# A decoder layer on one core: second state buffers, a final norm that begins before the last experts, a new step order, and one comparison of squares

## What was changed

`ST` and `cv` are doubled by batch parity; `inputs` waits for the retention of two batches before. On ScalarE the four `inputs` go to the front of the step, between the raw rows; on VectorE the rows of `retained` are spread over the step, the last of them ahead of `later_states` and of the last `head_out`. TensorE's order changes too. The sparse count compares the squares that ScalarE makes (now kept in fp32), and the maximum's residuals have the other sign, so that the first is an addition. The final loads wait for 30 experts; statistics and norm of all rows then run during the last two. Scatters of expert 30 wait until these loads have landed. The rows that the last two experts touched are gathered again, normalized again and scattered to the output (`redone`, once for each of the two).

```diff
-        ST = room.take(C, T)
-        cv = room.take(C, T)
+        ST = [room.take(C, T) for _ in range(2)]
+        cv = [room.take(C, T) for _ in range(2)]
...
-            sp.wait_ge(st_y, 32 * NE)
+            sp.wait_ge(st_y, 32 * (NE - 2))
             for b in range(NB):
                 src = acc_d[0:NTOK].rearrange("(n a p) d -> n p a d", a=TB, p=P)[b]
                 sp.dma_start(fin[b], src).then_inc(ld_f[b], 16)
             for b in range(NB):
-                sp.wait_ge(*fi_v.at("out", Batch(0, b)))
+                sp.wait_ge(*fi_a.at("out", Batch(0, b)))
...
             # TensorE's step
                 if s:
                     broadcast_decay(n - 1, 1)
+                    scores(n - 1, 2)
                     values(n - 1, 1)
                     broadcast_max(n - 1, 6)
                 if a:
                     queries(n, (0, 1, 2, 3))
-                if s:
-                    scores(n - 1, 2)
...
                 if s:
                     broadcast_decay(n - 1, 2)
-                    values(n - 1, 2)
-                    broadcast_decay(n - 1, 3)
+                    scores(n - 1, 3)
                 if a:
                     gates_sum(n)
-                if s:
-                    scores(n - 1, 3)
                 if r:
                     router_hidden(n - 2, 0)
+                if s:
+                    broadcast_decay(n - 1, 3)
+                if r:
                     router_stats(n - 2, a)
                     router_hidden(n - 2, 1)
                     router_hidden_stats(n - 2)
+                if s:
+                    values(n - 1, 2)
                 if a:
                     gate_columns(n)
-                if s:
-                    values(n - 1, 3)
+                    broadcast_max(n, 0)
+                    scores(n, 0)
                 if r:
                     router_logits(n - 2)
-                if a:
-                    broadcast_max(n, 0)
-                    scores(n, 0)
+                if s:
+                    values(n - 1, 3)
+                if a:
                     broadcast_max(n, 1)
                     state(n)
...
             # ScalarE's inputs and step
-                    act.wait_ge(*re_t.at(f"w{TB - 1}", b - 1))
+                    act.wait_ge(*re_t.at(f"w{TB - 1}", b - 2))
...
                 if s:
                     decays(n - 1, 2)
+                if x1:
+                    inputs(n + 1, 0)
                 if a:
                     raw_rows(n, 0)
                 if s:
                     decays(n - 1, 3)
+                if x1:
+                    inputs(n + 1, 1)
                 if a:
                     raw_rows(n, 1)
+                if x1:
+                    inputs(n + 1, 2)
+                if a:
                     raw_rows(n, 2)
+                if x1:
+                    inputs(n + 1, 3)
...
                 if a:
+                    gates_5(n)
                     gates_f(n)
-                    gates_5(n)
+                    decays(n, 0)
                     gates_g(n)
-                if x1:
-                    inputs(n + 1, 3)
...
             # VectorE
-                dve.scalar_tensor_tensor(g_r[0:NH], g_m[0:NH], -1.0, bfs[b.slot][0:NH], ALU.mult, ALU.subtract)\
-                    .then_inc(ga_v("r1"), 1)
+                dve.tensor_tensor(g_r[0:NH], g_m[0:NH], bfs[b.slot][0:NH], ALU.add).then_inc(ga_v("r1"), 1)
...
+            def router_sparse(b):
+
+                dve.wait_ge(*n3_a.at("sq", b))
+                dve.wait_ge(*ro_v.at("stats", b - 1))
                 for tb in range(TB):
-                    m = dve.scalar_tensor_tensor(junk[:, tb, :], x2[b.slot][:, tb, :], SPARSE, junk[:, tb, :], ALU.is_lt,
-                                                 ALU.mult, accum_out=nz[:, tb:tb + 1])
+                    m = dve.tensor_scalar(sqr[tb], sqr[tb], SPARSE_SQ, None, ALU.is_lt, ALU.add,
+                                          accum_out=nz[:, tb:tb + 1])
                 m.then_inc(ro_v("cnt"), 1)
...
+                x1 = x1 and not first          # in step 0 retained(1, c) stands between the norm's statistics
+                if x1:
+                    state_scan(n + 1, 0)
                 if s:
                     weigh(n - 1, 2)
                     head_out(n - 1, 1)
+                if x1:
+                    taps(n + 1, 0)
+                if s:
                     scale_queries(n - 1, 2)
+                    weigh(n - 1, 3)
                 if x1:
-                    retained(n + 1, 0)
-                if s:
-                    head_out(n - 1, 2)
-                    scale_queries(n - 1, 3)
-                    weigh(n - 1, 3)
+                    retained(n + 1, 1)
                 if a:
                     gates_2(n)
                     gates_3(n)
+                if s:
+                    scale_queries(n - 1, 3)
+                if a:
                     gates_4(n)
                 if x1:
-                    retained(n + 1, 1)
+                    state_scan(n + 1, 2)
+                if s:
+                    head_out(n - 1, 2)
+                if x1:
+                    taps(n + 1, 2)
                 if a:
                     gates_f(n)
                     weigh_values(n)
                     gates_g(n)
                 if x1:
-                    retained(n + 1, 2)
+                    retained(n + 1, 3)
+                if a:
+                    later_states(n)
                 if s:
                     head_out(n - 1, 3)
-                if x1:
-                    retained(n + 1, 3)
                 if r:
                     softmax_1(n - 2)
                 if a:
                     weigh(n, 0)
-                    later_states(n)
...
             for c in range(C):
                 retained(b0, c)
-                if c == 0:
+                if c == 2:
                     dve.wait_ge(ld_c, 16 * NCONST)
...
             # VectorE's part in expert(e): rows_out(e - 1) at j == 0 instead of j == 1, and
+                    if last and j < J:
+                        statistics(2 * j + 16, 2)
+                if isinstance(e.t, int) and e.off == NE - 2:
+                    redone_rows()
+                    statistics(0, 16)
+                if last:
+                    redone_statistics(0)
+                    redone_out(0)
...
             # GpSimd, behind the loop of experts
+            for n in range(4):
+                shifts(n)
+            scatter_columns(next_last)
+            for n in range(NB):
+                pool.wait_ge(ld_f[n], 16)
+            pool.wait_ge(*yr_v.at("y1", next_last))
+            hold(pool)
+            for k in range(2):
+                scatter_rows(next_last, k)
+            for n in range(4, 6):
+                shifts(n)
+            pool.wait_ge(*fq_v.at("rows", b0))
+            redone_gather(0)
+            for n in range(6, NB):
+                shifts(n)
+            redone_root(0)
+            scatter_columns(last_one)
+            pool.wait_ge(ld_r[0], 32)
+            hold(pool)
+            for k in range(2):
+                pool.wait_ge(*yr_v.at(f"y{k}", last_one))
+                scatter_rows(last_one, k)
+            redone_gather(1)
+            redone_scatter(0)
+            redone_root(1)
+            redone_scatter(1)
```

More of the change, by code:

```diff
@@ L48 @@
 MASKED = -1e30
+SPARSE_SQ = 9.99999996004197e-13
 R_AT = TB * GROW
[L50 removed]
+LN_EPS, CELL_EPS, A_SCALE = 1e-5, 1e-6, 0.05
 MAXBIT = 29
@@ L233, in decoder_kernel @@
         wgv = hg[:, 0, 0:C * 32].rearrange("p (c g) -> p c g", c=C)
[L234 to L235 removed]
+        stT = gpart
         zeros = room.take(2 * D)
         g_at = room.used
[L238 removed]
+        g_ig_rl, g_cs_ab, g_m, g_r = (room.take(T) for _ in range(4))
+        g_ig, g_rl = g_ig_rl[0:NH], g_ig_rl[32:GATE]
+        g_cs, g_ab = g_cs_ab[0:NH], g_cs_ab[32:GATE]
         g_m0 = room.take(T, dt=BF16)
@@ L391, in decoder_kernel @@
         yy = [room3.take(D + P) for _ in range(2)]
[L392 to L396, removed]
+        fin = [room3.take(TB, D) for _ in range(NB)]
+        fx = [room3.take(2, D) for _ in range(2)]
+        ln_st = [room3.take(TB, 6) for _ in range(NB)]
+        ln_mv = [room3.take(TB, 2) for _ in range(NB)]
+        ln_rs = [room3.take(TB) for _ in range(NB)]
+        ln_nb = [room3.take(TB) for _ in range(NB)]
+        fx_st = [room3.take(2, 6) for _ in range(2)]
+        fx_mv = [room3.take(2, 2) for _ in range(2)]
+        fx_rs = [room3.take(2) for _ in range(2)]
+        fx_f = room3.take(4)
+        fx_i = room3.take(4, dt=I32)
         Ub = bank[0:2]
@@ L433, in decoder_kernel @@
         st_f = sem("st_fin")
-        fb_v = steps("finstats_vector", ["bn", "aggr"], 2)
-        fi_v = steps("fin_vector", ["out"], 2)
-        fi_p = steps("fin_pool", ["eps", "rstd"], 2)
+        fb_v = steps("finstats_vector", ["bn", "aggr"], 0)
+        fi_p = steps("fin_pool", ["eps", "minus", "rstd", "shift"], 0)
+        fi_a = steps("fin_scalar", ["out"], 0)
```

(125 more changed lines are left out.)

118 lines of the change are left out of this document (53 added, 65 removed).

## The program it belongs to

```python
# 1: a decaying state, a projection, and a convolution of 5 taps along the rows
s = a * s + (1.0 - a) * xt                    # for each row, a = sigmoid(decay_logit)
y = S @ W.T + b + conv(x)
x = layernorm(x + y)
# 2: an mLSTM cell of 8 heads: gates, decayed scores, normalizer, head outputs, norm
C = qk * exp(log_D - max_log_D)
normalizer = maximum(abs(C.sum(-1)), exp(-max_log_D))
h = einsum('hst,htd->hsd', C / (normalizer + EPS), vh)
x = layernorm(x + layernorm(h) * ln_scale)
# 3: a router that also sees six statistics of the row, 32 experts, 160 rows each
sp = (abs(x) < 1e-06).mean(-1)                # one of the six statistics
...
idx = argsort(-score, axis=0)[:cap].T         # the rows of each expert, cap = 160
ye = einsum('ecj,eoj->eco', silu(gate) * upv, w_down)
out = zeros.at[idx].add(w * ye) + adapters
x = layernorm(x + out)
```

## Baseline

| what | time |
| --- | --- |
| median of the runs | 1846.84 us |
| the profiled execution, its span | 1846.76 us, 1844.9 us |
| pipeline, selection, experts, final norm (from the stretches used below) | about 685, 75, 1036, 49 us |
| busy in the span: TensorE, VectorE, ScalarE, GpSimd | 1525.6, 780.8, 466.0, 293.1 us |
| the sparse count, first pass (L1325), of one tile, 32 tiles | 422 ns |
| the sparse count, second pass (L1330), and its accumulator read | 686 and 82 ns |
| first residual of the maximum (L1299) and a subtraction of that shape (L1295) | 1200 and 682 ns |
| issue of one gather (L1815), of one scatter (L1827) on GpSimd | 1011 and 1599 ns |

### Profiler output for the unedited kernel

The page is one execution under the profiler, slowest core; times in us unless marked ns, Lnnn a source line. Parts: engine busy times, 40 slices in busy tenths (PEclk is TensorE's granted clock), DMA queues, the critical chain, the costliest instruction groups (busy, mean ns, idle before and its releaser), DMA issues.

```text
span 1844.9 us, 28642 instructions
## 1 busy us (share of the span) xinstructions
PE 1525.6 (83%) x11076; PEld 1163.4 (63%) x11076; DVE 780.8 (42%) x1829; ACT 466.0 (25%) x1133; POOL 293.1 (16%) x373
## 2 busy tenths in 40 slices
PE   3487888988988741179999999999999999999970
PEld 1255555555555520167878888888888888888860
DVE  5548889898896759931111111111111111111118
ACT  1544745746647330010101010101010101111100
POOL 2001111111111210011212121212121212121112
PEclk9697898987989765579999999999999999999995
DMA  5022132130321117017676767676767677777519
GB/s 148 1 69 69 46 115 69 47 115 14 101 46 47 46 46 307 0 45 283 219 288 222 284 219 285 221 284 225 278 228 276 227 276 234 269 237 267 182 23 356
DMA packets 91742, 309.71 MB, mean 168 GB/s; under 512 B 42326, under 2 KB 46428, under 8 KB 82332
## 3 DMA queue, kind: packets, MB, share of 16 engines
q1 hardware_dynamic: 78876, 287.87, 41.6%
q0 software_dynamic: 12800, 20.98, 7.0%
HBM read 272.52 MB, written 36.31 MB: 167 GB/s over the span
## 4 chain that ended last, share of the span: by engine, by line
PE 72%; DVE 14%; ACT 7%; issue 5%; DMA 1%; POOL 1%; SPq 0%; POOLq 0%; DVEq 0%; ACTq 0%
PE bank L854 34%; PE banks L866 14%; PE bank L568 6%; PE banks L869 4%; PE bank L704 3%; DVE arena L1165 2%; DVE arena L1532 2%; PE banks L658 2%; PE banks L642 1%; PE bank L570 1%; ACT arena L1000 1%; DVE arena L1665 1%; ACT arena L911 1%; DVE arena L1159 1%; ACT arena L926 1%
## 5 line engine op out<-in xcount | busy, mean ns | idle before, releaser
L854 PE MATMUL bank<-arena 128*128 128x160 f32 x4608 | 636.4, 300 | 0.7 <-issue 0.7
L854 PEld LDWEIGHTS bank<-arena 128*128 128x128 f32 x4608 | 628.7, 190 | 7.3 <-issue 7.3
L1648 DVE TENSOR_TENSOR arena<-arena,bank 128x160 f32<-128x160 f32 x256 | 82.2, 321 | 798.0 <-ACT arena L1124 798.0
L1124 ACT ACTIVATE arena<-bank 128x160 f32<-128x160 f32 x288 | 87.6, 304 | 855.6 <-PE bank L854 855.6
L866 PE MATMUL banks<-arena 128*128 128x512 f32 x576 | 255.6, 598 | 9.1 <-DVE arena L1650 9.1
L1827 POOL DMA_INDIRECT acc_rows<-arena,keep x64 | 102.3, 1599 | 777.1 <-DVE arena L1638 767.3
L866 PEld LDWEIGHTS banks<-arena 128*128 128x128 f32 x576 | 106.8, 190 | 139.0 <-issue 132.8
L568 PE MATMUL bank<-arena 128*128 128x512 f32 x256 | 133.3, 669 | 58.8 <-DVE arena L1165 58.8
L568 PEld LDWEIGHTS bank<-arena 128*128 128x128 f32 x256 | 53.2, 215 | 122.4 <-issue 87.0
L1165 DVE SCALAR_TENSOR_TENSOR arena<-arena 128x512 f32<-128x512 f32 x128 | 95.8, 748 | 3.4
L1000 ACT ACTIVATE arena<-bank,arena 128x128 f32<-128x128 f32 x256 | 72.9, 372 | 46.2 <-PE bank L543 46.2
(11 more groups left out here) (236 smaller groups left out, 1635.7 us busy)
## 6 DMA issues: line engine op xcount, KB each, us to landing
arena<-in_wup SPq DMA_DIRECT2D x32, 4096.0 KB, 12.5
arena<-in_wdn SPq DMA_DIRECT2D x32, 2048.0 KB
arena<-in_aup SPq DMA_DIRECT2D x32, 512.0 KB, 11.6
arena<-in_xT SPq DMA_DIRECT2D x8, 1024.0 KB, 5.3
arena<-in_kT SPq DMA_DIRECT2D x8, 1024.0 KB, 7.4
arena<-in_v SPq DMA_DIRECT2D x32, 256.0 KB, 7.6
x_rows<-arena SPq DMA_DIRECT2D x8, 1024.0 KB, 4.4
acc_rows<-arena SPq DMA_DIRECT2D x8, 1024.0 KB, 6.9
```

Source lines behind the costliest of these rows:

```text
L854: m = pe.matmul(u[:, g * CAP:(g + 1) * CAP], w, xeT[:, c, :], start=(c == 0), stop=(c == C - 1))
L1124: act.activation(sg[k], Ub[k][:, 0:CAP], ACT.Silu).then_inc(up_a(f"silu{j}"), 1)
L1648: dve.tensor_tensor(hact[:, j, :], sg[k], u, ALU.mult).then_inc(up_v(f"mul{j}"), 1)
```

## Timing with the edit

Run time went down by 5.0%.

The changed kernel takes 1754.93 us (median of four runs, 1753.6 to 1756.21), 92 us less than the kernel before (1846.91 us, now the median of four runs): ratio 0.9501, 95% interval 0.9485 to 0.9518.

A forecast was written before the change was run, and what follows sets the result against it. VectorE (64.8 of a 74.2 us step) and TensorE (63.4 us), waiting for each other in turn, were taken as the bound. Savings of 24 (steps), 5 (start), 2 (drain) and 33 us (tail) sum to 64: 1782 us, range 1763 to 1801.

The forecast's parts named there:

- The failed step: Steady batch steps: TensorE's 63 us and VectorE's remaining 62 us, in fixed orders, give back part of the saving, leaving 4 us.
- this term: Six steady steps of the batch pipeline: 4 us saved in each, 24 us in all.
- The count: Router's sparse count on VectorE: one pass over four tiles for two takes some 2.4 us off VectorE.
- The start: Start of the batch pipeline: constants no longer hold the second scan, some 5 us saved.
- the drain: End of the batch pipeline, from the last batch's retention to the selection: 2 us saved.
- The tail: After the last scatter: the final norm moves under the last two experts, about 15 us remain of 49, 33 us saved.
- The way to a slower kernel: Batch steps: ScalarE, waiting for x, stalls TensorE 6 us in each of eight; about 1862 us; slower at 0.03.
- TensorE's clock: Retention matmuls after TensorE's wait: the granted clock costs 1.6 to 3 us a step; rival from the experiments, no chance given.

## Afterwards

### Why the prediction was wrong

The direction was right; the size was not. The kernel fell by 92 us to 1754.9 us, where 64 us and 1763 us at the lowest had been forecast.

**The main cause.** Half of the gain, 45 us, is six steps of the batch pipeline, from batch 1 to batch 7: 438.9 us before, 393.9 after. In the kernel before, VectorE and TensorE waited for each other in turn: TensorE for the last taps of the next batch (4.3 us a step), then VectorE for what stands behind the retention matmuls on TensorE, the broadcast of the decays above all (3.1 us a step). Now the last row of scan and taps is made ahead of the later states and of the last head output; TensorE mostly finds it ready (0.8 us a step), and VectorE's waits fell from 8.1 to 2.2 us a step. With only these rows put one place later on VectorE, in the otherwise changed kernel, TensorE waits 9.2 us at the turn of a step, where it goes on to the next batch; the six steps take 436.8 us and the kernel 1799.6 us. A second cause is the router's count of values near zero, in one pass over each tile for two: with two passes again the kernel takes 1775.6 us. The two runs are not shares of one sum.

**The failed step: that the engines would give part of it back.** The prediction had found 5.8 us that leave the chain at the turn of the step (the two starts that it names, 373.28 and 378.96, are 5.7 us apart) and 2.4 us that leave VectorE, 8.2 us a step, and then took 4 us, on the ground that TensorE's 63 us and VectorE's 62 us in fixed orders would give the rest back. Next to nothing was given back: the six steps fell by 7.5 us each (45.0 / 6). VectorE was busy 64.0 of 73.8 us, so there were 9.8 us to win before its work set the step; 5.8 of them were won, and its work itself fell by 1.75 us. TensorE's time was no fixed sum either: its busy time fell from 63.6 to 60.5 us a step, with the granted clock at a mean of 0.96 for 0.91. Six times 3.5 us that were not counted are the 21 us by which this term was too small, most of the 28 us in all. The 5.7 us off the chain at the turn (9.9 us from the gates to the retention before, 4.2 us after) and the 5.8 us of VectorE's waits come out alike, but no run shows that the second is the first.

**The count.** 2.4 us of VectorE's time per batch had been assumed for it, about half of two passes of 4.76 us in all. Four comparisons with their sums take 4 x (680 + 82) ns = 3.05 us, 1.7 us less; but these instructions overlap in part, and with two passes back VectorE's busy time grows by 1.5 us a step. That the count acts on the time was right, and more so than its own length: with two passes back a step grew by 2.7 us.

**The start, the first step and the drain.** The start, up to the first retention matmul, gave 4.2 us, where 5 had been forecast as constants no longer hold the second scan: VectorE's wait of 4.2 us for them is gone. The drain, from the last batch's retention to the selection, gave 1.3 us for 2. The step from batch 0 to batch 1 gave another 3.1 us that had not been counted. In this step the rows of batch 1 now stand between the norm's statistics, but that is not shown to be the reason: with one pair of state buffers and these rows placed as in the other steps it took 56.7 us for 57.6, and the next step took 66.3 us for 62.8.

**The tail**, in which the final norm moves under the last two experts, was right in size and in its terms: 33 us forecast, 35.8 us measured from the last matmul to the end, and 14.6 us behind the last landing where about 15 us had been summed. Two gathers and their landing took 4.0 us for 4.5, the small norm 4.5 us for 4, two scatters and their landing 6.1 us for 5.7. Loads and norm work inside the last two experts cost nothing: from the selection to the last matmul the kernel takes 1093.8 us for 1094.8.

**The way to a slower kernel** was that ScalarE, waiting for the next x, would hold up TensorE by 6 us a step. It did not happen: from 80 to 500 us ScalarE waited for x 4.4 us in all, 3.8 us of it once.

**What the title of the change suggests and the runs do not bear out.** The second pair of state buffers is hardly needed: with one pair, and ScalarE's inputs behind the last raw rows, the kernel takes 1759.7 us and a steady step 66.5 us. The orders are what matters, and they belong together: with VectorE's old order alone the kernel took 1845.6 us, with TensorE's old order alone 1824.4 us, since VectorE then waits at new places (9.4 us a step for a head's values in the first, up to 6.2 us a step for the forget gates in the second).

**A rival that fell: TensorE's clock.** Behind TensorE's wait for the last tap, 2.2 to 5.6 us long, the first four retention matmuls took 5.2 to 6.7 us, and 3.6 us later in the step, with the granted clock at a mean of 0.91; in the changed kernel they mostly take 3.7 to 4.3 us. But with four matmuls of no use put into that wait in the kernel before, those of the retention took 3.6 or 3.7 us in most steps as well, and the kernel took 1848.7 us, no less than before; the six steps from batch 1 to batch 7 took 437.1 us for 438.9. VectorE's waits stayed at 8.0 us a step there, for 8.1. What the faster matmuls are worth once the rows are early was not tried.

How much of the step each engine's new order carries by itself stays open, since no half of the orders runs well with the old other half.

### What to carry to other kernels

Where two engines near their limit wait for each other in turn, the chain's cut may come in full: before a discount for "the other engine's limit" is taken, compare that engine's busy time with the step, for the difference (here 9.8 us on VectorE) is what can still be won; and that busy time can itself fall (here TensorE's by 3.1 us a step). Look for the last thing that the next step's first matmul needs, and put work that nobody waits for behind it; a second buffer is worth little if the first is free in time (4.8 us of 1755 here). Step orders of several engines are one design: with VectorE's or TensorE's old order alone the kernel lost 69 to 91 us of its 92.

### What the runs showed of the hardware that was not expected

The first residual of the maximum in the gates, now an addition of two operands on VectorE, was to be cheaper than the form with a scalar: a subtraction of that shape (L1342) takes 682 ns. It took 1201 ns in all eight steps, for 1200 before. One step of the changed kernel in the timeline, VectorE and then GpSimd:

```profile
262.68 0.68 DVE L1342 TENSOR_TENSOR arena<-arena 8x512 f32<-8x512 f32 x1
263.39 1.20 DVE L1346 TENSOR_TENSOR arena<-arena 8x512 f32<-8x512 f32 x1
```

```profile
262.72 1.33 POOL L1839 TENSOR_TENSOR arena<-arena 8x384 f32<-8x384 f32 x1 [12.46 <-DVE arena L1340]
264.13 1.15 POOL L1842 TENSOR_TENSOR arena<-arena 8x384 f32<-8x384 f32 x1
```

The addition starts while GpSimd's pass L1839 is under way and ends 0.54 us after it (264.59 for 264.05); the form before ended 0.54 us after the same pass as well (289.92 for 289.38). So the time seems to be that of a wait for GpSimd and not of the operation. The Trainium skill, "SBUF — State Buffer", sections "Who interferes with whom" and "Summary: rules for kernel authors", says that a VectorE instruction with two SBUF inputs contends with a GpSimd instruction that reads SBUF, and that the one issued later blocks fully; the trace agrees, with these 0.54 us beside it. Moving the GpSimd pass was not tried, so the cause is not shown.
